# The low-rank products of a feed-forward layer: the factor's low part in a fourth section of the stationary operand, two matmuls per tile in place of three

**Profile.** How to read it: one execution, slowest core, us unless ns; L and a number is a source line. 1 busy time by engine, 2 the same in 40 slices (tenths; PEclk the granted TensorE clock), 3 DMA queues, 4 the chain that set the end, 5 groups by cost and what they waited for, 6 DMA issues and landing times.

```text
span 274.1 us, 4319 instructions; the slowest of 8 cores (255.7 to 274.1 us)
## 1 busy us (share of the span) xinstructions
PE 255.8 (93%) x1539; PEld 232.0 (85%) x1539; DVE 200.6 (73%) x315; ACT 151.1 (55%) x327; POOL 80.7 (29%) x97
## 2 busy tenths in 40 slices
PE   5699989989999999899999999999999999999990
PEld 1599878988898798789998999888789999999980
DVE  2468989988989989988988847747655258576445
ACT  3366578368388478378557735456433256646211
POOL 0013446554264474354451414403300000000001
PEclk9689999999999999998888888888888888888887
DMA  6998524242345534543253410453121156786002
GB/s 144 290 302 233 176 78 116 79 144 88 115 153 155 153 119 154 154 155 115 77 192 117 140 55 0 153 150 99 42 77 48 32 172 146 277 211 166 0 0 77
DMA packets 12261, 35.30 MB, mean 129 GB/s; under 512 B 1488, under 2 KB 2128, under 8 KB 12240
## 3 DMA queue, kind: packets, MB, share of 16 engines
q1 hardware_dynamic: 12240, 35.03, 42.8%
HBM read 34.50 MB, written 0.52 MB: 128 GB/s over the span
## 4 chain that ended last, share of the span: by engine, by line
PE 67%; DVE 15%; ACT 8%; issue 6%; DMA 3%; SPq 1%; ACTq 0%; DVEq 0%
PE ps_out L373 7%; PE ps_out L374 7%; PE ps_out L375 7%; PE ps_proj L373 6%; PE ps_proj L374 6%; PE ps_proj L375 6%; PE ps_proj L426 6%; PE ps_scores L439 4%; ACT probs L678 3%; DMA x_raw<-x_cols 3%; ACT w_hi L643 2%; DVE w_lo L838 2%; PE ps_o L374 2%; PE ps_o L373 2%; PE ps_o L375 2%
## 5 line engine op out<-in xcount | busy, mean ns | idle before, releaser
L838 DVE TENSOR_TENSOR w_lo<-w_raw,w_hi 128x1024 fp32r<-128x1024 f32 (+2 forms) x67 | 78.1, 1174 | 13.1 <-ACT w_hi L643 13.1
L643 ACT ACTIVATE w_hi<-w_raw 128x1024 fp32r<-128x1024 f32 (+2 forms) x74 | 65.6, 914 | 3.2 <-DMA w_raw<-weights 2.7
L799 POOL TENSOR_TENSOR swapped<-swapped,cos_sin 128x512 f32<-128x512 f32 (+1 forms) x24 | 29.2, 1216 | 72.4 <-ACT swapped L664 72.4
L678 ACT ACTIVATE probs<-ps_scores,exp_bias 128x128 f32<-128x128 f32 x64 | 22.7, 366 | 39.1 <-DVE exp_bias L920 39.1
L373 PE MATMUL ps_proj<-x_hi,w_hi 128*128 128x256 f32 (+1 forms) x128 | 39.9, 312 | 0.8 <-DVE by_cos L874 0.4
L809 POOL TENSOR_SCALAR_AFFINE_SELECT masked<-pt_hi 128x512 fp32r<-128x512 f32 x32 | 28.9, 927 | 36.9 <-ACT pt_hi L685 36.9
L374 PE MATMUL ps_proj<-x_lo,w_hi 128*128 128x256 f32 (+1 forms) x128 | 38.1, 298 | 0.0
L375 PE MATMUL ps_proj<-x_hi,w_lo 128*128 128x256 f32 (+1 forms) x128 | 38.1, 298 | 0.0
L373 PE MATMUL ps_out<-w_hi,o_hi 128*128 128x512 f32 x64 | 27.5, 430 | 0.0
L374 PE MATMUL ps_out<-w_lo,o_hi 128*128 128x512 f32 x64 | 27.0, 421 | 0.0
L375 PE MATMUL ps_out<-w_hi,o_lo 128*128 128x512 f32 x64 | 27.0, 421 | 0.0
(11 more groups left out here) (139 smaller groups left out, 620.3 us busy)
## 6 DMA issues: line engine op xcount, KB each, us to landing
w_raw<-weights SPq DMA_DIRECT2D x47, 512.0 KB, 4.1
w_raw<-weights SPq DMA_DIRECT2D x16, 256.0 KB, 3.6
w_raw<-weights SPq DMA_DIRECT2D x11, 320.0 KB, 5.0
x_raw<-x_cols SPq DMA_DIRECT2D x4, 192.0 KB, 5.2
rows<-x_rows SPq DMA_DIRECT2D x1, 512.0 KB, 12.4
out<-rows SPq DMA_DIRECT2D x2, 256.0 KB, 2.3
cos_sin<-rope SPq DMA_DIRECT2D x1, 384.0 KB, 8.6
outside_sb<-outside SPq DMA_DIRECT2D x1, 256.0 KB, 12.3
```

The source lines that it names most:

```text
L643: act.activation(w_hi[:, split_slot(chunk), 0:wide], w_raw[:, raw_slot(chunk), 0:wide], ACT.Copy).then_inc(w_hi_done, 1)
L678: e = act.activation(place, merged_row, ACT.Exp, bias=exp_bias[:, s:s + 1], scale=SCALE, accum_out=sums[:, s:s + 1])
L799: pool.tensor_tensor(part, part, table, ALU.mult).then_inc(by_sin_done, 1)
L838: dve.tensor_tensor(out_, full, hi, ALU.subtract).then_inc(done, 1)
```

**Starting point.**

| | us |
|---|---|
| time, median of 3 runs (lowest to highest) | 259.27 (258.91 to 259.83) |
| profiled execution, slowest core (core 4) | span 274.1, granted clock 0.881 |
| profiled execution, core 0 | span 258.1, granted clock 0.979 |
| profiled execution, core 1 | span 255.7, granted clock 0.984 |
| page of core 4: PE busy / DVE / ACT | 255.8 (93%) / 200.6 (73%) / 151.1 (55%) |

**Reference program.**

```python
# x: (2, 1024, 512); 32 query heads, 8 key/value heads of 128; window 128; RANK 16; HIDDEN 1376; float32
def _lora_linear(x, w, a, b):
    base = einsum('bsd,od->bso', x, w)
    low = einsum('bsr,or->bso', einsum('bsd,rd->bsr', x, a), b)
    return base + low * 2.0

x = layernorm(x + attention(x) @ wo)            # rotary embedding, sliding window of 128, softmax
h1 = _lora_linear(x, w1, lora_A1, lora_B1)
h3 = _lora_linear(x, w3, lora_A3, lora_B3)
ffn = _lora_linear(silu(h1) * h3, w2, lora_A2, lora_B2)
x = layernorm(x + ffn)
```

**Patch.** The fourth section of the first factors' stationary tile, which held zeros, now holds the factor's low part (VectorE writes it in place, into the last 32 of each 128 columns of the high tile). A matmul of all 128 columns with the moving operand's high part then makes high x high in three sections and low x high in the fourth; a second matmul, of the first 96 columns only, adds high x low. The final matmul with the second factor sums the four sections, since the second factor now has a fourth copy. For the down chunks VectorE's one subtraction of 640 elements becomes one of 32 and one of 512; for the chunk `lora_a` one of 512 becomes one of 128 (4 times 32).

```diff
+WHOLE = 3 * SECTION
...
+            def stacked_sums(to, a, moving, start, stop):
+                if start:
+                    pe.matmul(to, a, moving[0], start=True, stop=False)
+                mm = pe.matmul(to[0:WHOLE, :], a[:, 0:WHOLE], moving[1], start=False, stop=False)
+                return mm if start else pe.matmul(to, a, moving[0], start=False, stop=stop)
+
...
                 for k in range(KD):
-                    mm = three(ps_low[:, cols], w(chunk, slice(k * P, (k + 1) * P)), y(k, cols), k == 0, k == KD - 1)
+                    mm = stacked_sums(ps_low[:, cols], w(chunk, slice(k * P, (k + 1) * P))[0], y(k, cols), k == 0, k == KD - 1)
                 mm.then_inc(low_done, 1)
...
-                mm = three(ps_low2[:, 0:OWN], w(chunk, slice(DIM, DIM + P)), (g_hi[:, s, :], g_lo[:, s, :]), t == 0, t == HT - 1)
+                mm = stacked_sums(ps_low2[:, 0:OWN], w(chunk, slice(DIM, DIM + P))[0], (g_hi[:, s, :], g_lo[:, s, :]), t == 0, t == HT - 1)
                 mm.then_inc(low2_done, 1)
...
-                else:
-                    cols = slice(0, WIDTH[chunk[0]])
-                    low(w_lo[:, s, cols], w_raw[:, r, cols], w_hi[:, s, cols].bitcast(f32), w_split)
+                    return
+                raw, hi = w_raw[:, r, 0:WIDTH[chunk[0]]], w_hi[:, s, 0:WIDTH[chunk[0]]]
+                if chunk[0] == "lora_a":
+                    raw, hi = (v.rearrange("p (k c) -> p k c", k=KD)[:, :, WHOLE:P] for v in (raw, hi))
+                    low(hi, raw, hi.bitcast(f32), w_split)
+                    return
+                wide = WIDTH[chunk[0]]
+                if chunk[0] == "down":
+                    wide, last = DIM, slice(DIM + WHOLE, DIM + P)
+                    dve.tensor_tensor(hi[:, last], raw[:, last], hi[:, last].bitcast(f32), ALU.subtract)
+                low(w_lo[:, s, 0:wide], raw[:, 0:wide], hi[:, 0:wide].bitcast(f32), w_split)
...
-        s[..., 0:3, 0:w.shape[-2], :] = w[..., None, :, :]
+        s[..., 0:w.shape[-2], :] = w[..., None, :, :]
```

**Estimate beforehand.** The prediction took TensorE as the limit where the change acts. Its terms, 1.3 + 0.44 + 0.39 - 0.1 = 2.0 us, gave a forecast of 257.2 us, range 256.3 to 258.7 us.

**After the run.** The kernel now needs 0.88% less time.

The changed kernel takes 257.26 us (median of 4 runs, 256.72 to 257.31) against 259.33 us (258.91 to 259.83): a ratio of 0.9912, with a 95% interval of 0.9896 to 0.9927. It is faster by about 2.1 us. In the profiled execution after, all eight cores are undisturbed, the rows of before come from the four undisturbed cores of theirs (0, 1, 6 and 7), and further down the ratios leave out, but the medians include, the few runs with a disturbed die (272 to 280 us).

A forecast was written before the change was run, and what follows sets the result against it.

The forecast's parts named there:

- TensorE is the limit where the change acts: From the second block's transposes to the last products, TensorE is busy 51.00 of 51.00 us, VectorE 30.92 us.
- The down tiles: Down steps: one matmul of 256 columns fewer per tile, 11 x 0.12 = 1.3 us gained, before the tail's loss.
- The loss at the tail: Last down tile: its product needs the gate's low part, landing at 247.22 us, so some 0.1 us is lost again.
- The second block's product: Second token block: four matmuls of 128 columns fewer at 0.11 us each, 0.44 us gained.
- The first block's product: Ahead of the dense stretch: 0.44 us of matmuls removed, 0.39 us counted, VectorE's wait before the second block's norm.
- VectorE's extra subtraction: Per down tile: 32 columns extra against 128 fewer in the main subtraction, with 20 us of slack; costs nothing.
- Narrow loads, or a switch of width: Strongest no-gain case: 19 matmuls cost 0.11 us more each, 2.1 us, time 259.3 us; within 0.3% given 0.13.

**Why the prediction was right, and where a term was off.**

The main cause: TensorE has 19 matmuls fewer. Fifteen of them, the 11 of the down tiles and the 4 of the second block's product, stood in a stretch that TensorE goes through without a gap, and gave 1.18 + 0.56 us; the 4 of the first block's product took away a wait of VectorE, and gave 0.36 us. With the third matmul put back in each of the 19 products, and all else as changed, the distance from the first low-rank matmul to the first final matmul of the output is 56.31 us again, as before the change, and the kernel takes 259.11 us (ratio 0.9988, 0.9972 to 1.0003, to the kernel before); with the change it is 54.21 us, and the kernel takes 257.26 us. The 2.10 us between the two distances are the whole of the measured gain of about 2.1 us. The time of 257.2 us that was forecast lies 0.06 us from the median; that it is so near is in part chance, since single runs of the changed kernel lie between 256.72 and 257.31 us and the terms were off by up to 0.12 us.

Point by point:

- **TensorE is the limit where the change acts.** Right for 15 of the 19 matmuls: from the second block's transposes on it was busy for 51.00 of 51.00 us, at the full granted clock, before and after. At the first block's product, which the prediction set apart, it wasn't: behind it TensorE idled 0.34 us for the transposes before the change, and 0.53 us after.
- **The down tiles: 11 matmuls of 0.12 us, less 0.1 us lost at the last tile, 1.2 us.** Right. The change made in the down steps alone shortened the distance by 1.17 us (56.31 to 55.14) and the time to 258.18 us. The loss at the tail came as forecast: the last tile's product waits for the gate's low part, 0.16 us of idle time that wasn't there before; by the spacing of 0.117 us, 11 x 0.117 - 1.17 = 0.12 us was lost.
- **The second block's product: 4 matmuls of 0.11 us, 0.44 us.** Mis-sized: it gave 0.56 us. The term priced only the matmul that was removed. But the second matmul also became narrower, 96 columns in place of 128, and with a moving operand of only 128 columns the load sets the rhythm: the next load starts 0.08 to 0.09 us after a 96-column load, and 0.11 us after one of 128. With the second matmul widened back to 128 columns, the product took 0.84 us in place of 0.74, against 1.29 us with three matmuls. So 0.45 us are the removed matmuls and 0.1 us the narrower loads.
- **The first block's product: 0.44 us of matmuls, of which 0.39 us pass on, since VectorE waited that long.** The mechanism was right, the size 0.03 us off. The product got 0.55 us shorter (1.39 to 0.84) and 0.36 us arrived at the second block's transposes; VectorE had no wait left, and its own chain to the norm took over. Its wait of 0.39 us could not go whole, since 0.03 us lie between two of its instructions that follow each other without a wait (after the change, on core 1, the one ahead ends at 192.29 us and the low part starts at 192.32). Moving VectorE's low part (0.29 us) into its wait for GpSimd brought the transposes 0.32 us nearer, which shows that this chain had kept the rest back; and with the second matmul widened the product took 0.95 us and they came no later.
- **VectorE's extra subtraction costs nothing.** Right for the time. The trace has it at 189 ns, eleven times, beside main subtractions of 685 ns in place of 822: 0.05 us more for each down chunk. From 196 to 247 us on core 1 VectorE is busy for 31.92 us where it was for 30.98. With all of VectorE's new work and the old number of matmuls, the distance was the old one to 0.01 us.
- **Narrow loads, or a switch of width, might cost 0.11 us each.** This was the way in which the gain would have vanished. It did not happen: the narrow load is cheaper where it shows at all, and hidden behind a moving operand of 256 columns, where a narrow and a wide matmul both cost 0.11 to 0.12 us.

The terms as measured: 0.36 + 0.56 + 1.18 = 2.10 us. The prediction's sum of 2.0 us was 0.1 us under, by the 0.12 us of the second block's product.

One thing stays open. Made in the two blocks' first products alone, the change gave 258.05 us, 1.3 us less than before (ratio 0.9942, 0.9924 to 0.9960), though the trace holds only 0.92 us of it. The mean of all cores' spans fell by 1.2 us, so part of the difference may be the choice of the slowest core; the rest was not placed.

**What to carry to other kernels.**

Where TensorE runs without a gap, a matmul taken out is worth the distance between two starts in that same stretch, once for each instance, less what the next wait takes back; look for that wait at both ends (here the norm's chain ahead, the gate's low part behind). Look also at what the engine does behind the place: where it waits already, a matmul taken out gives only what its result's reader had waited. If a change also narrows a matmul's stationary operand, price the narrower load too: with 128 moving columns it showed here (about 0.03 us a load), with 256 next to nothing of it did. A busy share of 100% can hide a short wait: here 0.12 us were lost inside a stretch that reads 51.00 of 51.00 us. A stationary section that holds zeros can hold the low part of a split operand, and one matmul does the work of two.

**What the runs showed of the hardware.**

- With 128 moving columns, a load of 96 columns is followed by the next after 0.08 to 0.09 us and one of 128 after 0.11 us. With 256 moving columns both are followed after 0.12 us. Neighbours of different width cost nothing extra in either case.
- The same stretch of a dense TensorE program repeats to 0.01 us over cores and kernels: 56.31 or 56.32 us on all twelve undisturbed cores with three matmuls per product. Timed medians move by a few tenths of a us, so such a distance tells apart what the times can't.
- With fewer matmuls TensorE may run into operands that come late. On core 0 of the changed kernel the distance was 54.66 us, 0.45 us over the others. Its waits from 226 to 236 us (who waited for whom, us in total, times, longest):

```profile
ACT w_hi L652 <- DMA w_raw<-weights: 0.8, 2, 0.5
PEld ps_o L497 <- DVE g_lo L847: 0.4, 1, 0.4
```

In the ten us before, ScalarE there waited 2.8 us for weights and VectorE 2.4 us for ScalarE; on core 1 it was 1.1 and 1.3 us, with no such wait of TensorE. Of the 40 cores in the five profiles with the change in whole or in part, six lost 0.1 to 0.5 us in this way, each at one product that waited for its gate's low part, and none of the twelve undisturbed cores with three matmuls everywhere did. Six of 40 against none of twelve can be chance: that the change made this likelier is suggested, not shown, and so is that the late weights caused it.
